# Attention products between the halves of Q/K; transfers in other rows and other cuts; the convolution kernels in one transfer, merged in row 0, taps built from row 1

**Profile.** The page is one execution under the profiler, slowest core; times in us unless marked ns, Lnnn a source line. Parts: engine busy times, 40 slices in busy tenths (PEclk is TensorE's granted clock), DMA queues, the critical chain, the costliest instruction groups (busy, mean ns, idle before and its releaser), DMA issues.

```text
span 571.0 us, 24298 instructions; the slowest of 8 cores (559.3 to 571.0 us)
## 1 busy us (share of the span) xinstructions
PE 513.8 (90%) x11098; PEld 409.3 (72%) x11098; DVE 395.6 (69%) x738; ACT 323.8 (57%) x581; POOL 208.7 (37%) x214
## 2 busy tenths in 40 slices
PE   4796888889998999988999898999999899997895
PEld 3486766668965778777975676788975787777872
DVE  5665888765697676673598676666588577773595
ACT  6655777775443677664353665674442676752431
POOL 9621333323344345333244334253155333511031
PEclk9977999999999999999999999999999999998898
DMA  7701333211025144311005233421004411120006
GB/s 174 177 20 25 88 88 93 81 32 32 4 72 171 43 125 135 87 32 32 3 30 171 86 88 87 124 81 32 3 2 146 122 49 32 37 54 3 2 1 226
DMA packets 42326, 41.24 MB, mean 72 GB/s; under 512 B 4464, under 2 KB 38768, under 8 KB 42224
## 3 DMA queue, kind: packets, MB, share of 16 engines
q1 hardware_dynamic: 42224, 39.68, 24.7%
HBM read 13.99 MB, written 12.85 MB: 47 GB/s over the span
## 4 chain that ended last, share of the span: by engine, by line
PE 70%; DVE 17%; ACT 6%; issue 4%; POOL 1%; DMA 1%; SPq 0%; POOLq 0%; DVEq 0%; ACTq 0%
PE ps L508 21%; PE ps L526 14%; PE ps L583 9%; PE ps L609 9%; PE ps L551 6%; DVE xb L982 6%; PE ps L570 4%; PE ps L650 4%; DVE O L967 3%; PE ps L628 2%; ACT xf L737 2%; DVE taps L988 2%; ACT taps L794 2%; DVE xc L975 1%; DVE pt L948 1%
## 5 line engine op out<-in xcount | busy, mean ns | idle before, releaser
L508 PE MATMUL ps<-xn,wqk 128*128 128x392 f16 x768 | 139.8, 336 | 1.3 <-DVE wqk L889 1.3
L410 POOL TENSOR_TENSOR Pn<-Pn,rs 128x392 f32<-128x392 f32 x64 | 53.7, 859 | 226.7 <-DVE rs L943 226.7
L508 PEld LDWEIGHTS ps<-xn,wqk 128*128 128x128 f16 x768 | 71.8, 97 | 56.8 <-issue 4.7
L526 PE MATMUL ps<-wv,xn 128*64 128x128 f16 x3072 | 97.0, 225 | 0.1
L526 PEld LDWEIGHTS ps<-wv,xn 128*64 128x64 f16 x3072 | 91.1, 113 | 5.6 <-issue 4.5
L418 POOL TENSOR_TENSOR xc<-O,xc 128x392 f16<-128x392 f32 x47 | 43.3, 935 | 118.4 <-ACT xc L789 118.4
L650 PE MATMUL ps<-xc,wp 128*128 128x392 f16 x384 | 68.9, 329 | 6.2 <-DVE xb L982 5.7
L737 ACT ACTIVATE xf<-xb,bna 128x392 f32<-128x392 f32 x64 | 70.2, 1105 | 4.3 <-DMA xb<-in_x 4.2
L889 DVE SCALAR_TENSOR_TENSOR q<-ps,q 128x392 f16<-128x392 f32 x64 | 34.1, 563 | 51.1 <-ACT q L748 50.1
L763 ACT ACTIVATE Pn<-Pn 128x392 f32<-128x392 f32 x64 | 34.5, 538 | 57.3 <-DVE Pn L934 57.3
L583 PE MATMUL ps<-pt,vc 64*64 64x49 f16 x3072 | 55.5, 217 | 11.4 <-issue 10.0
(11 more groups left out here) (75 smaller groups left out, 697.0 us busy)
## 6 DMA issues: line engine op xcount, KB each, us to landing
kd<-k SPq DMA_DIRECT2D x64, 196.0 KB, 3.3
xb<-in_x SPq DMA_DIRECT2D x24, 392.0 KB, 3.8
out_x<-xb SPq DMA_DIRECT2D x12, 784.0 KB, 5.6
out_x<-xb SPq DMA_DIRECT2D x2, 980.0 KB, 5.6
xb<-in_x SPq DMA_DIRECT2D x2, 784.0 KB, 8.8
xb<-in_x SPq DMA_DIRECT2D x2, 588.0 KB, 9.1
out_x<-xb SPq DMA_DIRECT2D x2, 588.0 KB, 4.4
O<-in_w_qk_t SPq DMA_DIRECT2D x1, 512.0 KB, 6.5
```

The costliest lines, as they stand in the source:

```text
L410: nc.gpsimd.tensor_tensor(Pw[:, b], Pw[:, b], rs[:, b].unsqueeze(2).broadcast_to([P, N2, T]), ALU.mult).then_inc(p_ready, 1)
L508: m = nc.tensor.matmul(tokens(qk_parts(0, g)[1]), wqk[:, u, kc, h * P:(h + 1) * P], xn[:, v, r % 2, kc, :, 0:T], start=(n == 0 and kc == 0 ...
L526: m = nc.tensor.matmul(ps[DH * e:DH * (e + 1), bank, j % WB * CP:(j % WB + 1) * CP], xn[:, u, r % 2, kc, j], wv[:, v, kc, e], start=(n == ...
```

**Timings so far.**

- time, median of 3 runs: 575.84 us (575.45 to 577.06)
- the profiled execution: 572.83 us, span 571.0 us on core 1, its slowest
- spans of the cores: 559.3 to 571.0 us
- busy: PE, weight loads, DVE, ACT, POOL: 90%, 72%, 69%, 57%, 37%
- mean DMA rate: 72 GB/s, q1 24.7% of 16 engines
- one row's attention product on PE; ACT's read of it: 1.64 us; 1.06 us
- chain that ended last, by engine: PE 70%, DVE 17%, ACT 6%, issue 4%, POOL 1%, DMA 1%

**Reference program.**

```python
qk = einsum('oc,bchw->bohw', w_qk, xw).reshape(b, 2, NH, DH, hw)   # 4 heads of 64
v  = einsum('oc,bchw->bohw', w_v, xw)
attn  = softmax(einsum('bnqd,bnkd->bnqk', q, k) / 8)
x_spa = einsum('bnqk,bnkd->bnqd', attn, vh)
c3, c5, c7 = depthwise 3x3, 5x5, 7x7 of v inside the window
xc  = x_spa * attn_w + c3 * c3_w + c5 * c5_w + c7 * c7_w + v
out = x + einsum('oc,bchw->bohw', w_proj, xc)
```

**Patch.**

- In iteration r, TensorE applies the attention of row r-2 between K and Q of row r, where it applied that of row r-1 at the end of the iteration. The last row's attention follows the loop.
- The three convolution kernels and the vectors beside them come in one transfer, issued before `w_v`. GpSimd merges them before it does anything else with inputs; the merged kernel is transposed and split in row 0 instead of iteration 1.
- Taps: two groups in each of iterations 1 to 6 and one in 7. The second group follows Q, ahead of the softmax transposition. ScalarE and VectorE clear a larger share of the taps' memory, and ScalarE casts the shift matrices.
- The next image's input loads, eight pieces in iterations 3 to 6 before, become four in iterations 2 to 5 and two after the row loop; the previous image's second-half stores go from iterations 1 and 2 to 6 and 7. Transfers of the row loop wait for scores, not for attention or for the last residual.
- K's block-diagonal copy is laid out so that each transfer writes one contiguous run per partition.

```diff
-        cw = sb("cw", [P, 3, KC])
-        kd = kd_flat[:].rearrange("p (u o e w t) -> p u o e w t", u=2, o=KC, e=2, t=T)
-        kd_rows = kd_flat[:].rearrange("p (u o e t) -> p u o e t", u=2, o=KC, e=2)
+        kd = kd_flat[:].rearrange("p (e u o w t) -> p u o e w t", u=2, o=KC, e=2, t=T)
...
         NQ, NV = KC * 2 * C, KC * 2 * CP
         w_in = staged(NQ + NV + 2 * C)
-        w7 = staged(KC * T).rearrange("p (o a b) -> p o a b", a=WS, b=WS)
-        w5 = staged(KC * 25).rearrange("p (o a b) -> p o a b", a=5, b=5)
-        w3 = staged(KC * 9).rearrange("p (o a b) -> p o a b", a=3, b=3)
+        NK = KC * (T + 25 + 9 + 3) + 2
+        k_in = staged(NK)
+        w7 = k_in[:, 0:KC * T].rearrange("p (o a b) -> p o a b", a=WS, b=WS)
+        w5 = k_in[:, KC * T:KC * (T + 25)].rearrange("p (o a b) -> p o a b", a=5, b=5)
+        w3 = k_in[:, KC * (T + 25):KC * (T + 34)].rearrange("p (o a b) -> p o a b", a=3, b=3)
+        cw = k_in[:, KC * (T + 34):KC * (T + 37)].rearrange("p (n o) -> p n o", n=3)
+        aw_in = k_in[:, NK - 2:NK]
         shift_f32 = staged(WS * G2 * WS, T).rearrange("p (c a b) -> p c a b", a=G2, b=WS)
...
+        EARLY, LATE = 2 * KC, KC
...
-        DVE_CLEARS, ACT_CLEARS = TAP_WORDS // 8, TAP_WORDS // 8
+        DVE_CLEARS, ACT_CLEARS = 3 * (TAP_WORDS // 8), 2 * (TAP_WORDS // 8)
...
-        TAPS_BY_ROW = (0, 0, 0, 3, 5, 7, 9, 11, TAP_GROUPS)
+        TAPS_BY_ROW = (0, 0, 2, 4, 6, 8, 10, 12, TAP_GROUPS)
...
-        LOAD_ROWS = range(3, 7)
+        LOAD_ROWS, STORE_ROWS = range(2, 2 + EARLY), range(2 + EARLY, 2 + EARLY + KC)
...
-            def load(n, pieces):
-                for c in pieces:
-                    sp.dma_start(piece(xb[:, n % 2], c), piece(x_v[n], c)).then_inc(x_loaded, 16)
+            def load(n, kc, lo, hi, a=slice(0, WS)):
+                sp.dma_start(rows_of(xb[:, n % 2, kc], lo, hi, a),
+                             rows_of(x_v[n][:, kc], lo, hi, a)).then_inc(x_loaded, 16)
...
+            sp.dma_start(k_in, taps_in).then_inc(loads, 16)
             sp.dma_start(w_in[:, NQ:NQ + NV], w_v_t).then_inc(wv_loaded, 16)
             for kc in range(KC):
                 sp.dma_start(rows_of(xb[:, 0, kc], 1, 4), rows_of(x_v[0][:, kc], 1, 4)).then_inc(x_second, 16)
-            for dst, src in ((w7, conv7), (w5, conv5), (w3, conv3), (cw[:], conv_w), (aw[:], attn_w)):
-                sp.dma_start(dst, src).then_inc(loads, 16)
             def spread_k(i, r):
                 sp.wait_ge(qk_lo, i * R4 + 4 * r + KC)
                 for e in range(2):
                     p = slice(DH * e, DH * (e + 1))
-                    sp.dma_start(kd_rows[p, :, :, e], k[p]).then_inc(k_spread, 16)
+                    sp.dma_start(kd_rows[p, e], k[p]).then_inc(k_spread, 16)
...
-                    if r <= 2:
-                        if i:
-                            sp.wait_ge(res_done, (i + 1) * R2)
-                            store(i - 1, r - 1, HALF, N1)
-                    elif i + 1 < B and r in LOAD_ROWS:
-                        sp.wait_ge(pv_done, i * R1 + r - 1)
-                        if r == LOAD_ROWS[0]:
-                            sp.wait_ge(stored, i * STORES * 16)
-                        n = PIECES // len(LOAD_ROWS)
-                        load(i + 1, range(n * (r - LOAD_ROWS[0]), n * (r - LOAD_ROWS[0] + 1)))
+                    if i + 1 < B and r in LOAD_ROWS:
+                        sp.wait_ge(s_done, i * R2 + 2 * r)
+                        if i and r == LOAD_ROWS[0]:
+                            sp.wait_ge(stored, (i * STORES - KC) * 16)
+                        kc, part = divmod(r - LOAD_ROWS[0], 2)
+                        load(i + 1, kc, 0, HALF, (slice(0, WS // 2), slice(WS // 2, WS))[part])
+                    elif i and r in STORE_ROWS:
+                        sp.wait_ge(s_done, i * R2 + 2 * r)
+                        store(i - 1, r - STORE_ROWS[0], HALF, N1)
                     if r < N1 or i + 1 < B:
                         spread_k(i, r)
                 if i + 1 < B:
+                    if i:
+                        sp.wait_ge(stored, i * STORES * 16)
+                    for kc in range(KC):
+                        load(i + 1, kc, HALF, N1)
...
+            merge_taps()
+            pool.wait_ge(bn_ready, 1)
+            for lo in range(DVE_CLEARS + ACT_CLEARS, TAP_WORDS, CLEAR):
+                m = nc.gpsimd.memset(taps_f32[:, lo:min(lo + CLEAR, TAP_WORDS)], 0.0)
+            m.then_inc(taps_zero, 1)
...
             split_xn(0, 1)
+            normalise_p(0, 0)
             split_xn(0, 2)
-            pool.wait_ge(loads, 16 * 5)
-            merge_taps()
-            normalise_p(0, 0)
...
                 pe.wait_ge(weff_ready, 1)
-                pe.wait_ge(s_read, 2)
                 for ob in range(KC):
                     m = nc.tensor.transpose(ps[0:T, SB, ob * P:(ob + 1) * P],
                                             w7[:, ob].rearrange("p a b -> p (a b)"), ident[:])
...
-                if i == 0 and r == 1:
+                if i == 0 and r == 0:
                     pe.wait_ge(weff_lo, 1)
...
+            transpose_weff()
             pe.wait_ge(weights_lo, 1)
             for b in range(2):
...
                         project_qk(i, r, (0, 1))
                     for g in taps_here[0:1]:
                         build_taps(r, g)
+                    if r >= 2:
+                        attend(i, r - 2)
                     if r < N1 or ahead:
                         project_qk(i, r, (2, 3))
                     else:
                         convolve(i, range(before))
-                    transpose_p(i, r - 1)
-                    if i == 0 and r == 1:
-                        transpose_weff()
                     for g in taps_here[1:]:
                         build_taps(r, g)
+                    transpose_p(i, r - 1)
                     if r < N1:
                         for b in range(2):
                             project_v(i, r, b)
                         all_scores(i, r)
                     elif ahead:
                         convolve(i, range(before))
-                    attend(i, r - 1)
+                attend(i, N1 - 1)
...
-                    act.wait_ge(x_loaded, (KC + image * PIECES) * 16)
+                    act.wait_ge(x_loaded, (image * (EARLY + LATE)) * 16)
+                elif image and r == HALF:
...
+            act.wait_ge(shift_drawn, 1)
+            nc.scalar.copy(shift, shift_f32).then_inc(shift_ready, 1)
             act.wait_ge(pads_zero, 5)
             qk_high(0, 0, (0, 1))
             normalise(0, 1)
             qk_high(0, 0, (2, 3))
+            act.wait_ge(weff_t_done, 1)
+            nc.scalar.mul(weff_flat[:, 0], ps[0:T, SB, 0:C], UP).then_inc(weff_hi, 1)
+            act.wait_ge(loads, 16)
+            nc.scalar.mul(aw[:], aw_in, 1.0 / UP_OUT).then_inc(aw_ready, 1)
             v_high(0, 0)
             normalise(0, 2)
...
+                    if i == 0 and r == 1:
+                        act.wait_ge(taps_zero, 4)
+                    for g in taps_here[0:1]:
+                        read_taps(g)
+                    if not taps_here and r < N1 and (ahead or r + 2 < N1):
+                        normalise(i, r + 2, (0,))
                     if r >= 2:
                         read_o(i, r - 2)
-                    for g in taps_here[0:1]:
-                        read_taps(g)
-                    if r < N1 and (ahead or r + 2 < N1):
-                        normalise(i, r + 2, (0,))
                     if r < N1 or ahead:
                         qk_high(i, r, (2, 3))
+                    for g in taps_here[1:]:
+                        read_taps(g)
                     pt_high(i, r - 1, (0, 1))
                     if i == 0 and r == 1:
-                        act.wait_ge(weff_t_done, 1)
-                        nc.scalar.mul(weff_flat[:, 0], ps[0:T, SB, 0:C], UP).then_inc(weff_hi, 1)
-                        act.wait_ge(loads, 16 * 5)
-                        nc.scalar.mul(aw[:], aw[:], 1.0 / UP_OUT).then_inc(aw_ready, 1)
                         act.wait_ge(wp_loaded, 16)
                         nc.scalar.mul(wp[:, 0].rearrange("p e n -> p (e n)"), w_in[:, NQ + NV:],
                                       UP_OUT).then_inc(weights_hi, 1)
-                        act.wait_ge(taps_zero, 3)
-                    for g in taps_here[1:]:
-                        read_taps(g)
                     if r < N1:
-                        v_high(i, r)
+                        v_high(i, r, (0,))
+                        if taps_here and (ahead or r + 2 < N1):
+                            normalise(i, r + 2, (0,))
+                        v_high(i, r, (1,))
                         if ahead or r + 2 < N1:
                             normalise(i, r + 2, (1,))
...
-            nc.vector.memset(taps_f32[:, 0:DVE_CLEARS], 0.0).then_inc(taps_zero, 1)
+            nc.vector.memset(taps_f32[:, 0:DVE_CLEARS // 3], 0.0).then_inc(taps_zero, 1)
...
```

(63 more changed lines are left out.)

**Outcome.** The edit saved 5.0% of the run time.

The changed kernel takes 547.0 us (median of 4, 545.29 to 548.0) against 575.64 us (the kernel before, median of 4): ratio 0.9495, 95% interval 0.9464 to 0.9526, 28.6 us faster. The forecast was 550 us.

The account below looks back on a forecast made before the run. TensorE, 90% busy, was taken to bound the kernel, so only its idle time could go. Savings of 4 + 6.8 + 4 + 11 = 26 us gave 550 us, range 542 to 561.

Parts of the forecast that it names:

- The attention product between K and Q: All images: attention product stops 10.0 us in 9 gaps, like late instructions; with the scores' waits, 11 of 16.9 us saved.
- The copy of K: All images: scores wait 6.9 us in 12 gaps, thought for this copy beside loads; shares the 11 us saving.
- Iteration 1: First image: loses the 3.65 us transposition wait for GpSimd and 1.6 us of attention; with two tap groups added, 4 us.
- Iteration 2: First image: 19.7 us with a 4.41 us wait for VectorE's taps read; becomes like iteration 3 or less, minus 6.8 us.
- Iterations 3 to 7: First image: scores wait 7.8 us for the second tap group's read; half counted, 4 us, as ScalarE and VectorE are nearly full.
- The other side: Some 28 iterations: ScalarE's attention-result read 1 us late before the next transposition, gain gone, 578 us; chance of slower 0.04.

**Why the prediction was right.**

The time was forecast at 550 us and came at 547.0 us, because both sources that the forecast named are real: waits of the first image, and waits of the scores and the attention product in all images. Two causes carry the 28.6 us.

- The place of the attention product is the larger one by the measured time. With the product and ScalarE's read of it put back to their old places the kernel took 560.45 us, ratio 0.9776 to the kernel before where the whole change has 0.9495: 2.8 points, some 16 us (11 to 22 us by the ends of the intervals). With loads, stores and the copy of K in their old places it is worth 2.0 points: 549.31 us with the move, 564.29 us without.
- The first image's part (early merge, two groups of taps in an iteration) left alone took 564.29 us, ratio 0.9823: 1.8 points, some 10 us.

The moved transfers carry the least. The measured time is that of the slowest core; the mean span of the eight cores in the profiled executions gives the place of the product less. It is 564.2 us before, 553.4 us with the first image's part alone, 549.9 us with product and read put back, 543.3 us with the transfers put back and 541.9 us with the whole change: 10.8 us for the first image's part, 8.0 us for the place of the product and 1.4 us for the transfers.

That the sum came within 3 us is in part luck. On the slowest cores iterations 3 to 7 of the first image gave 9.5 us where 4 us were forecast, while the end of that image lost 4.06 us and its row 0 1.21 us, which the forecast did not have.

**The attention product between K and Q (forecast: 11 us of idle time for this and the copy of K).** The forecast held that the product stops because its instructions come late, at the end of a long run of short ones, and that long matmuls in between would cure it. The mechanism held. The waits of scores and attention product went from 16.9 us (10.0 + 6.9) to 4.3 us (3.9 + 0.4) on the slowest cores, 12.6 us for the 11 forecast; other groups stop more than before, so all idle time without a visible cause went from 18.6 us (with 1.7 in the convolution) to 9.6 us (with 3.6 in the convolution, 1.2 in the taps and 0.5 in Q and K), 9.0 us. The stops of the attention product depend on its place: 3.9 us and 6.1 us where it stands between K and Q, 9.9 us and 13.6 us where it stands at the end, with new and with old transfers. On the average of the eight cores it is 3.1 us in both of the first and 8.8 and 11.0 us in the others, so this is no accident of one core. That they are late instructions is seen in the longest one. The chain of the kernel before around it (start us, us, what):

```profile
352.10 1.43 PE ps L583 x86
353.53 2.22 issue
355.75 0.38 PE ps L583 x8
```

and all transfers of the core from 353.2 to 356.0 us, 40 slices of 0.07 us:

```profile
DMA  0800000000000000000000000000000000000000
...
DMA packets 1, 0.02 MB, mean 6 GB/s; under 512 B 0, under 2 KB 0, under 8 KB 0
...
q8 instruction: 1, 0.02, 2.0%
```

TensorE stops in the middle of a group, after 86 of its 96 matmuls, where no semaphore stands; the only transfer in that time is one packet of the instruction queue, and work goes on some 2.4 us after it began. No other transfer of the core runs beside it. The others are alike: over the eight cores the product of the kernel before stops 56 times for more than 0.4 us, and each time work goes on 2.2 to 3.2 us after such a packet began, though the packets begin some 6.5 us apart (88 in 571.0 us); in the changed kernel there are 28 such stops. The page has 88 such packets with 1.44 MB, 16 KB each; TensorE has 22,196 instructions (11,098 matmuls and as many weight loads), so a packet holds some 250 of them if all are TensorE's. V, scores and attention at the end of an iteration ran through 480 instructions in about 6 us; with the 2.2 us of K, only 24 instructions, between scores and attention, the next packet mostly comes in time. The Trainium skill's page "Trainium Architecture — The Big Picture", section "The software stack", gives 64 bytes for an instruction; 1.44 MB over 22,196 is 65 bytes, so the trace agrees. The packets begin all through the execution, so the instructions come while the program runs.

**The copy of K (part of the same 11 us).** The forecast held that the scores wait for the copy of K because loads run beside it. Right that they wait for it: over the eight cores the kernel before has 81 gaps of this kind over 0.15 us, and in all of them the scores go on within 0.12 us of the copy's landing. Wrong on the loads: four of the 12 gaps of the slowest core lie in the last image, which loads nothing, and two of the four loaded iterations of the second image have none. The copies that are late have an instruction packet in them. One, with no load beside it (0.40 MB is the copy itself), from the rows of 244 to 257 us:

```profile
247.53 1.24 SPq L327 DMA_DIRECT2D kd<-k  x2
252.85 1.26 PE L551 MATMUL ps<-kd,q 128*64 128x98 f16 x48 [0.77 <-issue]
...
q1 hardware_dynamic: 544, 0.40, 13.2%
q8 instruction: 2, 0.03, 1.0%
```

A packet begins 2.8 us after the issue, and the copy lands 5.2 us after it. Over the eight cores, copies without a packet take 3.94 us (median, from the first issue to the landing of both halves); 79 of 256 take more than 0.85 us longer. In 78 of these a packet begins between issue and landing, and 48 have next to no other data beside them. Of the 72 copies in which a packet begins 2.4 to 2.9 us after the issue 71 are late; one that begins later mostly does no harm. That the packet holds the copy up is argued from this coincidence; no run moved the packets alone. Counted in the same way, the whole change leaves 14 late copies of 256, the move of the product alone 29, the new transfers alone 60, neither of them 73. The scores' wait goes the same way: 7.2 us with product and transfers in their old places, 1.6 us with only the product moved, 1.8 us with only the transfers moved, 0.4 us with both. Either cure takes most of it, so the two do not add up: one gives 1.64 us of cover, the other an earlier landing, a median of 3.0 us for 3.3 us over all copies.

**Iteration 1 (forecast 4 us).** The forecast took off the wait for GpSimd and the 1.6 us of attention that move on. The iteration went from 17.50 to 13.84 us, 3.66 us, but the attention was booked as saved. That product is only delayed: from K of the eighth iteration to the end of the first image the kernel got 4.06 us longer (48.97 to 53.03 us), 1.64 us of it this product. This was the weak step; 2.0 us were really gained, on a core that lost 1.22 us of the new iteration to a stop inside the taps and 1.60 us to Q, which took 3.81 us behind it for 2.21 us.

**Iteration 2 (forecast 6.8 us).** 19.72 to 12.86 us, 6.86 us. The forecast laid all of it to the third group of taps, and that is two thirds of it: with only the old distribution of the taps back, the iteration lasts 17.17 us on the average of the eight cores, against 12.86 us in the changed kernel and 19.38 us in the kernel before, and the kernel takes 556.2 us. Which of the other parts brings the last 2.2 us is not shown.

**Iterations 3 to 7 (forecast: half of 7.8 us).** The forecast had the scores' wait for the second group of taps halved. Under-sized: the scores no longer wait for taps at all, and the five iterations went from 70.64 to 61.14 us, 9.5 us. An undisturbed one fell from 13.56 to 12.39 us, 5.9 us for five; most of the rest is one late packet of the kernel before, a stop of 1.45 us, and what followed it: K took 3.60 us for 2.21 us, at a granted clock of 0.59. Averaged over the cores the five gave 7.9 us (69.06 to 61.18). The reason given for the half, full ScalarE and VectorE, did not come in this form, though the two are busier than before (85% and 87% of the iterations, 77% and 78% before); what came back is a wait of 0.58 us an iteration for VectorE's subtraction, because the first group now follows the scores with only K between.

**Row 0 (the first row, ahead of the row loop; not forecast).** 1.21 us longer: TensorE was idle for 2.01 us before its first projection instead of 1.29 us, the granted clock over the row is 0.83 instead of 1.00, so part of it ran at the lower of the two levels (1.2 and 2.4 GHz), and the projection took 5.88 us instead of 4.24 us.

**The other side (578 us if ScalarE's read of the attention result came late and held up the next transposition).** It did not happen: the changed kernel has no such wait. It was still the right thing to fear: with the transfers in their old places the transposition waited 2.5 us for the read, in two places, and with the product back at the end and the read left in its new place, the transposition waited 8.5 us for the read and the kernel took 567.68 us; with the read put back as well, 560.45 us.

**The transfers.** With loads, stores and the copy of K put back and all else changed the kernel took 549.31 us, ratio 0.9622. Against the changed kernel that is 2.3 us by the times and 1.3% by the ratios, whose intervals nearly touch. Averaged over the cores, images two to four take as long with the old transfers (380.7 us) as with the new (381.1 us) once the product stands between K and Q; with the product at the end the new transfers save 4.1 us there (390.6 to 386.5). So they are worth little beside the moved product. Part of their gain is given back: the loads behind the row loop run beside the convolution. TensorE's timeline there (L610 is the convolution, L607 with the transfers put back), changed kernel:

```profile
247.79 0.97 PE L610 MATMUL ps<-vc,taps 128*128 128x64 f16 x27
251.56 9.42 PE L610 MATMUL ps<-vc,taps 128*128 128x64 f16 x261 [2.79 <-issue]
```

and with the transfers put back:

```profile
252.62 8.68 PE L607 MATMUL ps<-vc,taps 128*128 128x64 f16 x288
```

The one has a stop of 2.79 us, the other none. Averaged over the cores, with the product between K and Q, the convolution stops for 3.9 us with the late loads and 0.4 us without them; with the product at the end, 5.0 us and 1.8 us. These stops too end 2.2 to 3.2 us after an instruction packet began, and in the longest ones the packet itself begins late: 0.4 us after TensorE had stopped in the one above, 1.9 us after in a stop of 4.34 us with product and read put back. No stop of the convolution in a kernel without the late loads shows that. So the likely path is that the load traffic holds back the start of the packet; no run has tested it apart.

**What to carry to other kernels.**

When a tuned TensorE stream shows idle time inside a group of matmuls that wait for no semaphore, look for a packet of the instruction queue shortly before its end, and look for one in every small transfer that lands late. Put long matmuls between the runs of short ones before touching the transfers: that cured most of both here. A group that is moved takes its reader with it: the place of the product was worth some 16 us of the slowest core's time together with its read, while the product without the read created 8.5 us of new waits. Work that only moves to a later stage is not saved; book it where it lands.

**What the runs showed of the hardware.**

TensorE's instructions come in packets of 16 KB during the run, and a late packet stops the engine, for 2.22 us in the longest case of the kernel before, with no other transfer of the core under way. Work goes on 2.2 to 3.2 us after the packet began, in all 56 stops over 0.4 us of the attention product. A copy of 2 x 196 KB in which such a packet begins 2.4 to 2.9 us after the issue lands some 1.2 us late (5.12 us for 3.94 us, medians; 71 of 72 late). The work behind a stop can then run slow: Q and K behind the 2.22 us took 5.54 us at a granted clock of 0.75, so part of it ran at the lower level, and 4.25 us at 1.00 elsewhere.
